# Attention pooling with layer norm: VectorE's program as a loop of four tiles, its rows by scalar-tensor-tensor operations, moments of finished rounds on ScalarE

### What does this kernel compute?

```python
# x: (512, 200, 128) float32, lengths: (512,)
scores = jnp.einsum('bld,d->bl', x, w_att) + b_att[0]
mask = jnp.arange(L)[None, :] < lengths[:, None]
scores = jnp.where(mask, scores, -jnp.inf)
attn = jax.nn.softmax(scores, axis=-1)
pooled = jnp.einsum('bld,bl->bd', x, attn)
mu = jnp.mean(pooled, axis=-1, keepdims=True)
var = jnp.var(pooled, axis=-1, keepdims=True)
out = (pooled - mu) * jax.lax.rsqrt(var + 1e-5) * ln_gamma + ln_beta
```

### Which lines change?

VectorE's program becomes 2 unrolled tiles, a loop of 4 tiles that runs seven times, and 2 unrolled tiles. Since the slot of a tile then differs from one pass to the next (8 slots, 4 tiles), a row's address in the loop comes from a register, over one tensor that holds all eight slots, and a wait for a load is a wait for both slots that the place in the loop can mean; two semaphores get a credit of one load at the start. The fused multiply-and-sum of a row is made by `scalar_tensor_tensor` in place of `tensor_tensor_reduce`. The mean and variance of the first three rounds are made by ScalarE: it copies the sums with an accumulated row sum, scales that to the negative mean, and squares the centred values with an accumulated sum. VectorE keeps the batch-norm operations of the last round alone.

```diff
-        xs = [sb(f"x_slot{s}", [P, ROWS, D]) for s in range(SLOTS)]
+        x_slots = sb("x_slots", [P, SLOTS, ROWS, D])
+        xs = [x_slots[:, s, :, :] for s in range(SLOTS)]
...
             def keep_round(g):
-                act.wait_ge(mean_var_ready, g + 1)
-                act.copy(of_round(moments_kept, g), mean_var[:, :]).then_inc(moments_kept_ready, 1)
-                act.copy(of_round(raw, g), raw_ps[:, 0:D]).then_inc(raw_copied, 1)
+                act.wait_ge(raw_summed, GROUPS * (g + 1))
+                act.activation(of_round(raw, g), raw_ps[:, 0:D], ACT.Copy,
+                               accum_out=raw_sum[:, bass.ds(g, 1)]).then_inc(raw_copied, 1)
+
+            def negate_mean(g):
+                act.wait_ge(raw_copied, g + 1)
+                act.mul(neg_mean[:, bass.ds(g, 1)], raw_sum[:, bass.ds(g, 1)], -1.0 / D).then_inc(neg_mean_ready, 1)
+
+            def sum_squares(g):
+                act.wait_ge(neg_mean_ready, g + 1)
+                act.activation(squares[:, :], of_round(raw, g), ACT.Square, bias=neg_mean[:, bass.ds(g, 1)],
+                               accum_out=square_sum[:, bass.ds(g, 1)]).then_inc(squares_summed, 1)
...
+            def wait_for_rows(k, m, load):
+                if k is None:
+                    wait_landed(dve, m // SLOTS, m % SLOTS, load)
+                elif load == 0:
+                    even, odd = HEAD_DVE + m, (HEAD_DVE + m + LOOPED) % SLOTS
+                    dve.wait_ge(x_landed[even], 16 * (k // 2 + 1))
+                    dve.wait_ge(x_landed[odd], 16 * ((k + 1) // 2 + 1))
+                else:
+                    dve.wait_ge(x_rest_landed[HEAD_DVE + m], 16 * (k // (PASSES - 1) + 1))
+
+            def row_of(k, m, j):
+                if k is None:
+                    return xs[m % SLOTS][:, j, :]
+                return x_slots[:, bass.ds(number(k, m) % SLOTS, 1), j, :].rearrange("p o d -> p (o d)")
...
-                    done = dve.tensor_tensor_reduce(dve_prods[:, i % 2, n, :], xs[i % SLOTS][:, j, :],
-                                                    w_ps, 1.0, 0.0, ALU.mult, ALU.add,
-                                                    scores[:, i % BUFS, j:j + 1])
+                    done = dve.scalar_tensor_tensor(dve_prods[:, h, n, :], row_of(k, m, j), 1.0, w_ps,
+                                                    ALU.mult, ALU.mult, accum_out=scores[:, b, j:j + 1])
...
-            def read_raw(g):
-                dve.wait_ge(raw_summed, GROUPS * (g + 1))
-                dve.bn_stats(stats[:, :], raw_ps[:, 0:D]).then_inc(stats_ready, 1)
-
-            def moments(g):
-                dve.bn_aggr(mean_var[:, :], stats[:, :]).then_inc(mean_var_ready, 1)
...
-            each_tile(dve, step)
+            for m in range(HEAD_DVE):
+                step(None, m)
+            with dve.Fori(0, PASSES) as k:
+                for m in range(LOOPED):
+                    step(k, m)
+            for m in range(HEAD_DVE + LOOPED * PASSES, TILES):
+                step(None, m)
```

More of the change, by code:

```diff
@@ L47, in attention_pool_layernorm @@
     HEAD = 6
+    HEAD_DVE, LOOPED, PASSES = 2, 4, 7
+    CREDITED = (6, 7)
     def tile(g, i):
@@ L138, in attention_pool_layernorm @@
         mean_var = sb("mean_var", [P, 2])
-        moments_kept = sb("moments_kept", [P, ROUNDS, 2])
+        raw_sum = sb("raw_sum", [P, LAST_ROUND])
+        neg_mean = sb("neg_mean", [P, LAST_ROUND])
+        squares = sb("squares", [P, D])
+        square_sum = sb("square_sum", [P, LAST_ROUND])
         eps_z2 = sb("eps_z2", [P, ROUNDS])
@@ L204, in attention_pool_layernorm @@
         rstd_ready = sem("rstd_ready")
-        moments_kept_ready = sem("moments_kept_ready")
+        neg_mean_ready = sem("neg_mean_ready")
+        squares_summed = sem("squares_summed")
         var_eps_ready = sem("var_eps_ready")
@@ L224, in landed_of, with landed_count @@
                     x_rest_landed[i % SLOTS])
+        def landed_count(s, n):
+            return 16 * (n + 1 if s in CREDITED else n)
         def wait_landed(eng, g, i, k):
             if k == 0:
-                eng.wait_ge(landed_of(g, i, k), 16 * (g + i // SLOTS + 1))
+                eng.wait_ge(landed_of(g, i, k), landed_count(i % SLOTS, g + i // SLOTS + 1))
             elif isinstance(g, int):
@@ L335, in across @@
                 return v.unsqueeze(1).to_broadcast([P, LAST_ROUND, D])
[L337 to L340, removed]
+            pool.wait_ge(squares_summed, LAST_ROUND)
+            pool.tensor_tensor(var_eps[:, :], square_sum[:, :], eps_z2[:, done], ALU.add).then_inc(var_eps_ready, 1)
+            pool.tensor_tensor(centred[:, :, :], raw[:, done, :], along(neg_mean[:, :]),
+                               ALU.add).then_inc(centred_ready, 1)
             pool.wait_ge(centred_ready, 1)
@@ L386, in copy_partial, with square_z @@
                 act.copy(partial[:, half, :], partial_ps[half][:, 0:D]).then_inc(partial_copied, 1)
-            def square_z(g):
+            def square_z(g, eps):
                 act.wait_ge(z_summed, GROUPS * (g + 1))
                 act.activation(eps_z2[:, bass.ds(g, 1)], z_ps[:, 0:1], ACT.Square,
-                               scale=LN_EPS ** 0.5).then_inc(eps_z2_ready, 1)
+                               scale=eps ** 0.5).then_inc(eps_z2_ready, 1)
             def step(g, i):
@@ L404, in step @@
                         act.copy(rest_rep[:, :], z_ps[:, D:3 * D + 1]).then_inc(rest_rep_ready, 1)
+                    if n == 0 and since(g, i, SLOTS) and i % SLOTS == 5:
+                        negate_mean(g + i // SLOTS - 1)
                     if n == 0 and is_last(g, i):
@@ L413, in step @@
                     add_penalty()
+                if since(g, i, SLOTS) and i % SLOTS == 5:
+                    sum_squares(g + i // SLOTS - 1)
                 if since(g, i, SLOTS) and i % SLOTS == 3:
-                    square_z(g + i // SLOTS - 1)
-                if since(g, i, SLOTS) and i % SLOTS == 5:
+                    square_z(g + i // SLOTS - 1, D * LN_EPS)
+                if since(g, i, SLOTS) and i % SLOTS == 4:
                     keep_round(g + i // SLOTS - 1)
@@ L423, in _ @@
             act.wait_ge(var_eps_ready, 1)
-            act.activation(std[:, 0:LAST_ROUND], var_eps[:, :], ACT.Sqrt).then_inc(std_ready, 1)
-            square_z(LAST_ROUND)
+            act.activation(std[:, 0:LAST_ROUND], var_eps[:, :], ACT.Sqrt, scale=1.0 / D).then_inc(std_ready, 1)
+            square_z(LAST_ROUND, LN_EPS)
             copy_partial(LAST_ROUND, SLOTS - 2)
             act.wait_ge(eps_z2_ready, ROUNDS)
-            act.wait_ge(mean_var_ready, ROUNDS)
+            act.wait_ge(mean_var_ready, 1)
             act.activation(std[:, LAST_ROUND:ROUNDS], mean_var[:, 1:2], ACT.Sqrt,
@@ L437, in _ @@
                 pe.sem_inc(x_rest_landed[i], 16)
+            for s in CREDITED:
+                pe.sem_inc(x_landed[s], 16)
             pe.wait_ge(ones_made, 1)
@@ L523, in find_padding, with number @@
                                   ALU.is_ge).then_inc(is_pad_ready, 1)
-            def score_rows(g, i, lo, hi):
-                rows = dve_rows_of(g, i)
-                waited = max([load_with(g, i, j) for j in rows[:lo]], default=-1)
-                for n, j in list(enumerate(rows))[lo:hi]:
[L529 to L532, removed]
-                    done = dve.tensor_tensor_reduce(dve_prods[:, i % 2, n, :], xs[i % SLOTS][:, j, :],
-                                                    w_ps, 1.0, 0.0, ALU.mult, ALU.add,
-                                                    scores[:, i % BUFS, j:j + 1])
+            def number(k, m):
+                return m if k is None else HEAD_DVE + LOOPED * k + m
@@ new lines, in base, with rows_of, load_of @@
+            def base(k, m):
+                return m if k is None else HEAD_DVE + m
+            def rows_of(k, m):
+                return dve_rows_of(base(k, m) // SLOTS, base(k, m) % SLOTS)
+            def load_of(k, m, j):
+                if k is None:
+                    return load_with(m // SLOTS, m % SLOTS, j)
+                return [n for n, (lo, hi) in enumerate(LATE_LOADS) if lo <= j < hi][0]
+            def wait_for_rows(k, m, load):
[7 more added lines that the diff above has]
+                    dve.wait_ge(x_rest_landed[HEAD_DVE + m], 16 * (k // (PASSES - 1) + 1))
@@ new lines, in row_of, with score_rows @@
+            def row_of(k, m, j):
+                if k is None:
+                    return xs[m % SLOTS][:, j, :]
+                return x_slots[:, bass.ds(number(k, m) % SLOTS, 1), j, :].rearrange("p o d -> p (o d)")
+            def score_rows(k, m, lo, hi):
+                rows = rows_of(k, m)
+                waited = max([load_of(k, m, j) for j in rows[:lo]], default=-1)
+                b, h = base(k, m) % BUFS, base(k, m) % 2
+                for n, j in list(enumerate(rows))[lo:hi]:
+                    load = load_of(k, m, j)
+                    if load > waited:
+                        wait_for_rows(k, m, load)
```

(53 more changed lines are left out.)

### What does the profiler show before the change?

How to read it: one execution, slowest core, us unless ns; L and a number is a source line. 1 busy time by engine, 2 the same in 40 slices (tenths; PEclk the granted TensorE clock), 3 DMA queues, 4 the chain that set the end, 5 groups by cost and what they waited for, 6 DMA issues and landing times.

```text
span 141.6 us, 5803 instructions
## 1 busy us (share of the span) xinstructions
PE 70.5 (50%) x1704; PEld 59.6 (42%) x1704; DVE 123.1 (87%) x1137; ACT 104.8 (74%) x667; POOL 120.4 (85%) x116
## 2 busy tenths in 40 slices
PE   3050004852844538437787444446854444456980
PEld 2020004641744436325675433335744444446860
DVE  1569898969989698989989898999999999999833
ACT  1277677985878598758878798888878898987660
POOL 7257669969899699889999999999999999999852
PEclk9999999999699856997558999995599999999998
DMA  4999999999999999999999999999999999980002
GB/s 102 434 430 434 422 425 427 423 423 423 423 424 420 422 420 427 423 419 422 430 427 423 430 430 419 430 423 434 417 413 418 419 419 417 411 319 30 7 0 74
DMA packets 6664, 52.87 MB, mean 373 GB/s; under 512 B 758, under 2 KB 1401, under 8 KB 3449
## 3 DMA queue, kind: packets, MB, share of 16 engines
q1 hardware_dynamic: 6192, 52.50, 89.0%
q10 hardware_dynamic: 456, 0.20, 0.5%
HBM read 52.43 MB, written 0.26 MB: 372 GB/s over the span
## 4 chain that ended last, share of the span: by engine, by line
DMA 33%; POOL 28%; issue 13%; ACT 13%; PE 6%; SPq 2%; DVE 1%; POOLq 1%; ACTq 0%; DVEq 0%
DMA x_slot<-r_padded_embeddings_dram 33%; POOL pool_prods L299 20%; ACT pool_prods L361 10%; POOL weights L309 8%; PE partial_ps L465 6%; ACT probs L370 2%; SPq L244 2%; PE raw_ps L485 1%; ACT partial L386 0%; DVE result L650 0%; DVE stats L575 0%; ACT std L429 0%; POOLq L228 0%; DVE turned L556 0%; DVE neg_max L567 0%
## 5 line engine op out<-in xcount | busy, mean ns | idle before, releaser
L533 DVE CUSTOM_DVE_ANT_0 dve_prods<-x_slot,vec_ps 128x128 f32<-128x128 f32 x515 | 113.5, 279 | 9.4 <-DMA x_slot<-r_padded_embeddings_dram 9.4
L361 ACT ACTIVATE pool_prods<-pool_prods 128x128 f32<-128x128 f32 x285 | 84.1, 297 | 27.1 <-POOL pool_prods L299 26.6
L299 POOL TENSOR_TENSOR pool_prods<-x_slot,w_rep 128x640 f32<-128x640 f32 (+1 forms) x64 | 88.4, 1402 | 15.6 <-DMA x_slot<-r_padded_embeddings_dram 15.5
L465 PE MATMUL partial_ps<-x_slot,weights 128*32 128x128 f32 x1600 | 65.1, 306 | 59.5 <-POOL weights L309 59.3
L465 PEld LDWEIGHTS partial_ps<-x_slot,weights 128*32 128x32 f32 x1600 | 54.0, 122 | 68.4 <-POOL weights L309 66.5
L361 ACT ACTIVATION_READ_ACCUMULATOR pool_prods<-pool_prods 128x1 f32 x285 | 53.4, 187 | 0.0
L533 DVE DVE_READ_ACCUMULATOR2_ANT scores<- 128x1 f32 x515 | 42.0, 82 | 0.0
L309 POOL TENSOR_TENSOR weights<-probs,sel 128x400 f32<-128x400 f32 x31 | 26.9, 870 | 0.5 <-ACT probs L370 0.5
L370 ACT ACTIVATE probs<-masked,neg_max 128x25 f32<-128x25 f32 x32 | 9.6, 301 | 1.4 <-DVE neg_max L567 1.4
L485 PE MATMUL raw_ps<-partial,fold 128*32 128x128 f32 x32 | 7.2, 311 | 0.4 <-ACT partial L386 0.4
L370 ACT ACTIVATION_READ_ACCUMULATOR probs<-masked,neg_max 128x1 f32 x32 | 6.0, 186 | 0.0
(11 more groups left out here) (49 smaller groups left out, 28.0 us busy)
## 6 DMA issues: line engine op xcount, KB each, us to landing
x_slot<-r_padded_embeddings_dram SPq DMA_DIRECT2D x25, 1600.0 KB, 13.7
x_slot<-r_padded_embeddings_dram SPq DMA_DIRECT2D x5, 832.0 KB, 13.4
x_slot<-r_padded_embeddings_dram SPq DMA_DIRECT2D x5, 768.0 KB, 11.8
x_slot<-r_padded_embeddings_dram SPq DMA_DIRECT2D x3, 512.0 KB, 5.7
x_slot<-r_padded_embeddings_dram SPq DMA_DIRECT2D x2, 576.0 KB, 8.4
x_slot<-r_padded_embeddings_dram SPq DMA_DIRECT2D x1, 320.0 KB, 13.1
x_slot<-r_padded_embeddings_dram SPq DMA_DIRECT2D x1, 192.0 KB, 13.1
out_dram<-result ACTq DMA_DIRECT2D x1, 192.0 KB, 2.0
```

The costliest lines, as they stand in the source:

```text
L299: pool.tensor_tensor(pool_prods[:, i % 2, lo - first:hi - first, :], xs[i % SLOTS][:, lo:hi, :], w_rep[:, :].unsqueeze(1).to_broadcast([P, ...
L361: done = act.activation(prods, prods, ACT.Copy, accum_out=scores[:, i % BUFS, j:j + 1])
L465: done = pe.matmul(into[PB * q:PB * (q + 1), 0:D], weights[:, b, j, :], xs[i % SLOTS][:, j, :], start=(m < GROUPS), stop=(m >= 2 * ROWS - ...
L533: done = dve.tensor_tensor_reduce(dve_prods[:, i % 2, n, :], xs[i % SLOTS][:, j, :], w_ps, 1.0, 0.0, ALU.mult, ALU.add, scores[:, i % BUFS ...
```

### How fast was the old version?

| | before |
|---|---|
| time, median of 3 runs | 143.76 us |
| time of the profiled execution | 144.66 us |
| its span | 141.6 us |
| VectorE (DVE) busy | 123.1 us (87%) |
| GpSimd (POOL) busy | 120.4 us (85%) |
| ScalarE (ACT) busy | 104.8 us (74%) |
| TensorE (PE) busy | 70.5 us (50%) |
| HBM read | 52.43 MB |

### Faster or slower?

The changed kernel takes 141.80 us (median of 4 runs, 141.74 to 142.44), the kernel before 143.68 us (median of 4 runs, 143.57 to 143.83).

The account below looks back on a forecast made before the run. Input was taken to bound the kernel until about 126 us, then a backlog on GpSimd and ScalarE. Moved statistics came to about 0, rows and loads stayed unchanged, giving 143.7 us, range 143.0 to 146.5 us.

Parts of the forecast that it names:

- Loads arrive as before and the end is the same: Whole kernel: with the row's rate unchanged and address computing hidden, input loads and end time stay as they were; change about 0.
- full DMA engines: Between 80 and 100 us: input bounds the kernel, DMA at 426 GB/s, VectorE busy 19.43 of 20 us, GpSimd 18.85.
- The row's rate: VectorE's rows: the new form keeps the old rate, 0.21 us each, with an estimated 15 ns per row to spare.
- A tile's load at the rate of the forecast: Input phase: 1.6 MB at 426 GB/s takes 3.86 us, against some 3.6 us for 16 rows and half a chain.
- The computing of addresses: VectorE's loop: computing the slot's address is hidden behind the row before, so it adds no time.
- Moving the moments from VectorE to ScalarE: Last round: at most 0.3 us off VectorE's backlog, about as much more for ScalarE, which has idle time; together about 0.
- GpSimd's backlog: After the last load, about 126 us: GpSimd's spreads from 127.62 us and last products from 130.09 us set the end.
- The feared 20 ns more for each row: Some 510 rows: 10 us more, less 7 us of VectorE waiting, makes 3 us, about 146.8 us; chance of slower 0.37.

### Why was the prediction wrong?

The forecast was 143.7 us, with 143.0 to 146.5 us as its range; it came to 141.8 us.

**The main cause.** VectorE's program became shorter, and so less of its code had to be fetched while the input was being loaded. Program code comes through the same DMA engines as the input: each of the 12 slow input packets in the trace of the kernel before begins where a packet of code ends. A fetch of 8,192 bytes held one DMA engine up by about 0.98 us (0.33 us, and 660 ns on the packet behind it). Every input tile is split over 16 shares, one for each DMA engine, and VectorE and GpSimd start on it only when the last has landed. In the kernel before, the last share came 3.2 us after the median one, after the change 1.6 us, because two fetches that met the DMA engine already last, at 44.74 and 57.24 us, were gone (data packets followed end to start by their times put both on one engine). So GpSimd, which multiplies part of each tile, began tile 25, the last for which it waited, at 105.09 us in place of 106.85 us, and its last products, on which the end hangs, 1.77 us earlier. With the new operations put into VectorE's old, long program the kernel took 143.78 us, as much as before; with the changed kernel's loop partly unrolled again it took 143.93 us (unrolled ahead of the loop) and 143.99 us (behind it), and in the latter the delays moved: GpSimd no longer waited long at 48 and 61 us but at 102 and 118 us, behind fetches at 98.47 and 114.20 us.

**"Loads arrive as before and the end is the same" was the step that failed.** The forecast took the landing of the input as unchanged, since the new rows cost VectorE no more time. That was drawn from full DMA engines: 426 GB/s between 80 and 100 us. After the change that rate was 428 GB/s, so the mean indeed hardly moved. But the mean is over 16 engines, and a tile waits for the slowest. The rate could not show that one engine was 3.2 us behind; the 16 increments of each load's semaphore do. The Trainium skill says on its page "DMA: Bandwidth & Descriptors", section "Why a DMA increments its semaphore by 16 and not by 1", that only the full 16 means that all data has landed. The kernels here wait for all 16: in the kernel before, tile 13's last increment came at 60.61 us, 3.40 us after the median one, and GpSimd's products of that tile began at 60.74 us; no run reads a tile earlier.

**The change was costed by its operations alone.** The forecast put the batch-norm operations, the new rows and the address registers into its sum, and left out the length of the program. The Trainium skill's page "Runtime: NRT & Kernel Launch", section "Instruction fetch mechanics", says that an engine's sequencer fetches the next block of code by its own DMA queue while the current one runs, and calls the cost of crossing from one block to the next mostly hidden. For VectorE itself that holds here: the profile puts its waits before rows in the kernel before all down to input (9.4 us). It does not hold for the load that shares the DMA engine: there two fetches cost 1.3% of the kernel.

**What was right.** The row's rate was taken as unchanged: 279 ns before and after, one row every 0.21 us. (A tile's load at the rate of the forecast is 3.85 us and not 3.86 us, which changes nothing.) The computing of addresses was taken as hidden: before the rows there is 0.2 us of issue time in all. Moving the moments from VectorE to ScalarE and changing the row's form were taken as worth nothing together: with them alone the kernel came to 1.0011 times the time before (0.9991 to 1.0030). The end was said to hang on GpSimd's backlog and not on VectorE: from its last wait for input to its last products it took 23.24 us before and 23.23 us after. What sets the start of that backlog is the landing of the tiles, and that had been taken as fixed. The forecast also put that start too late, at about 126 us; GpSimd's last wait for input ended at 106.85 us. The feared 20 ns more for each row did not come.

**What stays open.** Of the 1.88 us between the medians, the earlier start of GpSimd's last products accounts for 1.77 us; the rest was not traced. The last input landed 1.64 us earlier (128.60 us in place of 130.24 us), but it is not what set the end of these two kernels, where the last mask waits for ScalarE, which sums GpSimd's products. One fetch in the stretch, at 27.02 us, still goes with a step of about 1 us at tile 6 in the changed kernel; a program without it was not tried. Nor was the short loop with the old row operation and the old moments, so that the gain needs neither of the new operations is inferred.

### What carries over to other kernels?

In a kernel that is bound by its loads, program code is traffic on the same DMA engines, so straight code that runs during the loads can have a price although the engine that runs it does not wait for it: here about 1 us for each 8 KB fetch that met the DMA engine already last. Look at the landing of single loads, share by share, and not at the mean rate: here a step that never went back was a single engine that had been held up. Before unrolling a loop further or adding a long prologue, compare the times of the code packets in the trace with the tiles that land late.

### What did the runs show of the hardware that was not expected?

A packet of 8,192 bytes of code took 0.31 to 0.33 us, but the data packet of 12,800 bytes behind it took 828 to 1141 ns where 480 is usual: the larger part of the price is not the code itself.

Four fetches of 16,384 bytes (1.06 to 1.11 us each, and 942 to 981 ns for the packet behind) are in both kernels between 30 and 60 us. They take longer than the small ones, yet the last share does not add them up: at tile 13 of the kernel before, the three next-latest shares are 1.5 to 1.6 us behind the median while the last is 3.40 us behind. Followed by their times, each data packet starting within 5 ns of the end of the one before it, the packets behind these four are on other engines than those behind the fetches of 8,192 bytes at 29.40, 44.74 and 57.24 us, which are all on one. So what counted here is how many fetches met the same engine, not how many bytes of code there were.

The delay is not made up while the DMA engines stay full: the lag at tile 13 of the kernel before is 3.40 us, and 3.19 us at its last load 70 us later.
